# A two-layer graph network on one core: message buffers and update loads in four places instead of two, and a ten-instruction chain for the reciprocal deviation

## The chip, the cores and the metric

The kernel runs on one core of a Trainium2 chip. The metric is the device time in microseconds (us) of one execution; lower is better.

## The reference

50,000 nodes with 128 features pass through two graph layers over 12,500 edges, whose destination indices (`dst`) are sorted. Cut to what matters:

```python
h = jnp.maximum(_layernorm(x, axis=-1), 0.0)
# layer 0
neigh  = segment_sum(h[src], dst, num_segments=N)
u_edge = segment_sum(edge_attr_128, dst, num_segments=N)
hid = relu((neigh + u_edge) @ W1 + b1)
out = hid @ W2 + b2 + h
x = x + _layernorm(out) * gamma + beta
# layer 1
h = jnp.maximum(_layernorm(x, axis=-1), 0.0)
messages = silu(concatenate([h[src], edge_attr_128], axis=1) @ mw1 + mb1)
aggregated = segment_sum(messages, dst, num_segments=N)
updated = silu(concatenate([h, aggregated], axis=1) @ uw1 + ub1) @ uw2 + ub2
x = x + (h + updated)
```

## The kernel before

Everything is done in groups of 896 rows (`GR`, seven tiles of 128). There are 56 groups of nodes (DENSE), 14 groups of edges gathered by source (SRC) and the same 14 groups of edges gathered by destination (DST). The program is a software pipeline written out by hand: every engine runs its own `step(t)` for each tick, and in tick `s` the group `q = s` enters, while groups that entered earlier are at later steps. The 84 entering groups are ordered SRC and DENSE in turn (ticks 0 to 27), four DENSE, DST and DENSE in turn (ticks 32 to 59), and 24 DENSE.

Each group needs three layer normalisations: of x, of layer 0's output, and of x after layer 0. VectorE (DVE in the rows) takes their statistics (`pair_stats`, L268), and once in a tick one chain of small instructions (`chain`, 128x21 elements each) turns the statistics of three groups into `rstd` and `minus_mean_rstd` by a magic-number start and three Newton steps. The chain's instructions stand between the other instructions of VectorE's tick (`chain(t, k)`, k from 0 to 11); number 11 (L1158) is the one that ScalarE (ACT) waits for before its seven L876 activations.

A DENSE group's own end is: transpose of h on TensorE (L1039), copy to SBUF by VectorE (`h1T`, L1246), the matmul with UW (L1080), silu on ScalarE (L932), a second matmul (L1028), and the addition by VectorE (`y`, L1239), stored by SyncE's queue (L724). In a SRC tick VectorE also runs a scan over the columns (L280) that makes the segment sums; it reads what TensorE's L1087 transposed. In the DST ticks ScalarE's `hidden` activations (L888) and TensorE's L997 and L1008 are layer 0's two-layer network.

Layer 1's messages start at tick 64 (`MSG0`), message group n at tick 64 + n, beside the DENSE groups: SyncE loads its operands (L737, L738), GpSimd (POOL) overwrites gathered rows with seven indirect DMAs one tick later (L848), TensorE multiplies (L1100, L1101), ScalarE applies silu into `VT[n % 2]` (L961), VectorE scans in tick 69 + n (L280), and SyncE loads the scan's mask (L743) and stores messages (L747) and sums (L751):

```python
first = 0.0 if n == 0 else SUM[(n - 1) % 2][:, GR - 1:GR]
return dve.tensor_tensor_scan(SUM[n % 2][:], MASK[n % 2][:], values, first, ALU.mult, ALU.add)
```

Mask, messages and sums have two buffers each, so scan n waits until the store of sum n - 2 has landed, and a load of mask n until scan n - 2 is done.

The update (tick 90 on, 14 groups) loads three operands per group (`update_sync`, L414, L417, L420), multiplies (L457, L458), applies silu (L442), transposes h and multiplies again (L469, L473), adds (L432), and scatters the rows to `out` with seven indirect DMAs of GpSimd (L493). Its first two operands have two buffers; the second is read until L473's group is done, so a load waits for the result two groups back. SyncE's queue is in order: an instruction that waits holds all behind it.

## Time and profile before

| | us |
|---|---|
| median of 3 runs (1399.58 to 1414.09) | 1400.82 |
| the profiled execution | 1409.93 |
| its span in the trace | 1408.1 |
| VectorE busy | 1009.4 |
| ScalarE busy | 852.8 |
| TensorE busy | 845.9 |
| GpSimd busy | 734.3 |

The profiled execution took 1.8 us more than its span. No engine is busy for the whole span; each stage of the pipeline has its own limit, so the busy totals say little, and the rows further down are read by stage.

### The profile page before, as it was taken

Reading aid. Unit: us, or ns where it says so; the run is one execution under the profiler, and the core shown is the slowest. Engines: PE = TensorE matmul, PEld = TensorE weight load, DVE = VectorE, ACT = ScalarE, POOL = GpSimd, SP = SyncE. Lnnn points to the kernel's source line nnn. Section 1 sums busy time; section 2 is a strip of 40 time slices with the busy share of each in tenths; the row PEclk is TensorE's granted clock in tenths of the full one; section 3 lists DMA queues with packets and bytes.
Section 4 is the critical chain, followed back from the end, with each engine's and each line's share of the span. In section 5 each row is a group of like instructions: output and inputs, shape, how many; then the busy total and the mean of one; then the engine's idle time right before and its main releaser. Section 6 shows DMA issues by size and latency. Waiting matters only on the chain. (4 is left out here: it accounts for less than half of the span.)

```text
span 1408.1 us, 14305 instructions
## 1 busy us (share of the span) xinstructions
PE 845.9 (60%) x3726; PEld 529.7 (38%) x3726; DVE 1009.4 (72%) x2596; ACT 852.8 (61%) x1948; POOL 734.3 (52%) x794
## 2 busy tenths in 40 slices
PE   1124423423347998898989538665564767777772
PEld 1012212312224666464646324342342434433431
DVE  4786788787789989999998999766566879300000
ACT  1477567756679888888888778654554767300000
POOL 5787556676115776777776008534434000056654
PEclk9997666765568999999999667887777879978776
DMA  5456435444434223342524245534534331434440
GB/s 155 108 163 151 135 120 168 152 149 125 150 110 136 65 95 134 108 168 100 177 97 153 99 164 170 184 132 152 188 126 171 131 131 53 144 134 149 152 139 31
DMA packets 74480, 189.01 MB, mean 134 GB/s; under 512 B 19981, under 2 KB 22918, under 8 KB 74396
## 3 DMA queue, kind: packets, MB, share of 16 engines
q1 hardware_dynamic: 55580, 168.57, 35.0%
q0 software_dynamic: 18816, 19.51, 5.3%
q8 instruction: 30, 0.49, 0.1%
q14 instruction: 54, 0.44, 0.1%
HBM read 104.12 MB, written 90.22 MB: 138 GB/s over the span
## 5 line engine op out<-in xcount | busy, mean ns | idle before, releaser
L876 ACT ACTIVATE work<-x_in,minus_mean_rstd,rstd 128x128 f32<-128x128 f32 x588 | 234.9, 481 | 175.0 <-DVE minus_mean_rstd L1158 175.0
L796 POOL DMA_INDIRECT x_in<-in_x,gather_index x196 | 231.5, 1181 | 58.6 <-issue 58.6
L1080 PE MATMUL ps<-h1T,UW 128*128 128x512 f32 x224 | 133.5, 732 | 178.3 <-DVE h1T L1246 178.3
L949 ACT ACTIVATE h<-x,minus_mean_rstd,rstd 128x128 f32<-128x128 f32 x588 | 234.6, 483 | 0.0
L897 ACT ACTIVATE work<-work,minus_mean_rstd,rstd 128x128 f32<-128x128 f32 x588 | 234.2, 481 | 0.0
L1039 PE MATMUL ps<-ident,h 128*128 128x128 f32 x392 | 65.6, 318 | 213.3 <-ACT h L949 212.9
L386 POOL TENSOR_TENSOR sink<-ones 1x1 f32<-1x1 f32 x84 | 22.6, 269 | 266.1 <-ACT work L876 125.0
L268 DVE BATCH_NORM_STATS2 stats<-x_in 128x6 f32<-128x256 f32 x336 | 141.1, 423 | 12.7 <-DMA x_in<-in_x,gather_index 12.7
L932 ACT ACTIVATE silu<-ps,UB 128x896 f32<-128x896 f32 x56 | 56.1, 1003 | 154.8 <-PE ps L1080 146.5
L268 DVE BATCH_NORM_STATS2 stats<-work 128x6 f32<-128x256 f32 x336 | 140.8, 420 | 0.0
L1080 PEld LDWEIGHTS ps<-h1T,UW 128*128 128x128 f32 x224 | 48.8, 240 | 237.1 <-DVE h1T L1246 198.1
L829 POOL DMA_INDIRECT map_value<-slot_of_node_scratch,map_index x98 | 120.5, 1230 | 32.6 <-issue 32.6
L1039 PEld LDWEIGHTS ps<-ident,h 128*128 128x128 f32 x392 | 53.3, 164 | 218.5 <-ACT h L949 218.5
L848 POOL DMA_INDIRECT msg_h<-h_dst_scratch,gather_index x98 | 115.3, 1177 | 31.0 <-issue 31.0
L813 POOL DMA_INDIRECT slot_of_node_scratch<-map_value,map_index x98 | 108.4, 1106 | 27.8 <-issue 27.8
L268 DVE BATCH_NORM_STATS2 stats<-x 128x6 f32<-128x256 f32 x336 | 119.3, 418 | 2.9
L432 DVE TENSOR_TENSOR y<-ps,x_in 128x896 f32<-128x896 f32 x14 | 15.3, 1091 | 143.7 <-PE ps L473 143.7
L997 PE MATMUL ps<-uT,W 128*128 128x512 f32 x224 | 98.7, 563 | 26.7 <-ACT hidden L888 26.7
L493 POOL DMA_INDIRECT out<-y,gather_index x98 | 96.6, 986 | 33.2 <-issue 33.2
L1024 PE MATMUL ps<-h,ident 128*128 128x512 f32 x224 | 113.4, 634 | 0.0
L1028 PEld LDWEIGHTS ps<-UW,silu 128*128 128x128 f32 x784 | 104.9, 206 | 19.2 <-issue 5.5
L1028 PE MATMUL ps<-UW,silu 128*128 128x128 f32 x784 | 104.0, 288 | 0.9 <-ACT silu L932 0.9
(109 smaller groups left out, 1638.5 us busy)
## 6 DMA issues: line engine op xcount, KB each, us to landing
x_in<-in_x SPq DMA_DIRECT2D x56, 448.0 KB, 4.8
out<-y SPq DMA_DIRECT2D x56, 448.0 KB
same_key_row<-same_key_scratch SPq DMA_DIRECT2D x28, 448.0 KB, 6.0
sumT_scratch<-sumT SPq DMA_DIRECT2D x28, 448.0 KB, 4.8
uT<-sumT_scratch SPq DMA_DIRECT2D x28, 448.0 KB, 5.2
e_in<-in_e SPq DMA_DIRECT2D x14, 448.0 KB, 4.0
eT_scratch<-hidden SPq DMA_DIRECT2D x14, 448.0 KB, 2.6
vT_scratch<-vT SPq DMA_DIRECT2D x14, 448.0 KB, 3.6
```

The costliest lines, as they stand in the source:

```text
L268: return dve.bn_stats(st[:, which, 2 * j:2 * j + 2, :].rearrange("p t k -> p (t k)"), paired(rows, j))
L796: pool.indirect_dma_start(out=X[(s + 3) % 4][:, u, :], out_offset=None, in_=x, in_offset=bass.IndirectOffsetOnAxis(ap=IX[n % 2][:, u:u + 1 ...
L813: pool.indirect_dma_start(out=slot_d, out_offset=bass.IndirectOffsetOnAxis(ap=MX[n % 2][:, u:u + 1], axis=0), in_=MV[n % 2][:, u:u + 1], i ...
L829: pool.indirect_dma_start(out=MV[n % 2][:, u:u + 1], out_offset=None, in_=slot_d, in_offset=bass.IndirectOffsetOnAxis(ap=MX[n % 2][:, u:u ...
L848: pool.indirect_dma_start(out=MH[n % 4][:, u, :], out_offset=None, in_=hd_d, in_offset=bass.IndirectOffsetOnAxis(ap=IX[n % 2][:, u:u + 1], ...
L876: ins = act.activation(W[s % 4][:, u, :], X[s % 4][:, u, :], ACT.Relu, bias=nb[:, 0, u:u + 1], scale=rs[:, 0, u:u + 1])
L897: ins = act.activation(W[(s - 2) % 4][:, u, :], W[(s - 2) % 4][:, u, :], ACT.Identity, bias=nb[:, 1, u:u + 1], scale=rs[:, 1, u:u + 1])
L949: ins = act.activation(H1[q % 2][:, u, :], Z[q % 4][:, u, :], ACT.Relu, bias=nb[:, 2, u:u + 1], scale=rs[:, 2, u:u + 1])
L1024: pe.matmul(PS[2][:, lo:hi], ID[:], flat(H1[(s - 6) % 2])[:, lo:hi], start=False, stop=False, skip_group_check=True)
L1028: ins = pe.matmul(PS[2][:, u * P:(u + 1) * P], S1[n % 2][:, u, :], U2[:], start=False, stop=True, skip_group_check=True)
L1039: ins = pe.transpose(PS[0][:, u * P:(u + 1) * P], H1[(s - 5) % 2][:, u, :], ID[:])
L1080: ins = pe.matmul(PS[0][:, lo:hi], UW[:, 0, :], flat(HT[number(s - 5) % 2])[:, lo:hi], start=True, stop=True)
```

## The change

Three things are edited. The stage of the messages gets four places each for messages (`MT`), masks (`MMASK`) and sums (`MSUM`), the added ones in buffers that other stages have finished with (`h1T_dst`, `uT`, `hidden`); its mask is loaded at two ticks after the message enters instead of four. The update gets four places for its first two operands (`UA`, `UHT`), the added ones in `sumT` and `vT`. The chain has ten instructions instead of twelve: one Newton step with a changed constant and one step of third order take the place of three Newton steps. The parts of the diff left out give the semaphores four places and replace the buffers' names in the matmuls.

```diff
@@ -41,7 +41,8 @@
 EPS = 1e-5
 FAR = 1 << 17
 MAGIC = 1597463007.0
-CHAIN = 12
+CHAIN = 10
+NEWTON = (3 / 8) ** 0.2
 PAIRS = (G + 1) // 2
 
 SRC, DST, DENSE = "src", "dst", "dense"
@@ -247,6 +248,9 @@
         HALVES = ((0, 512), (512, GR))
         MH = tiles("msg_h", 4)
         MQ = [E[0], E[1], *tiles("msg_eT", 2)]
+        MT = [VT[0][:], VT[1][:], HTD[0][:], HTD[1][:]]
+        MMASK = [MASK[0][:], MASK[1][:], UT[0][:], UT[1][:]]
+        MSUM = [SUM[0][:], SUM[1][:], HD[:, 2, :], HD[:, 3, :]]
 
         def message(t, back=0):
 
...
@@ -390,7 +394,9 @@
             return t.at(lambda q: q - UPD0, back), t.s - back - UPD0, 0 <= t.s - back - UPD0 < NG
 
 
-        UA, UHT, UZ = UT, HTD, X
+        UA = [UT[0][:], UT[1][:], SUM[0][:], SUM[1][:]]
+        UHT = [HTD[0][:], HTD[1][:], VT[0][:], VT[1][:]]
+        UZ = X
         US, UY = HT, Y
         UPS = [(PS[1], PS[3]), (PS[0], PS[2])]
 
@@ -403,18 +409,15 @@
             if not there:
                 return
             if n == 0:
-                sp.wait_ge(hid_mm, HC * NG)
                 sp.wait_ge(h_done, NQ)
                 sp.wait_ge(x_beta, NQ)
-                for k in range(2):
-                    sp.wait_ge(msum_stored[k], 16 * (NG // 2))
-                    sp.wait_ge(htd_stored[k], 16 * (NG // 2))
-            if n >= 2:
-                sp.wait_ge(um_done, i - 1)
-            sp.dma_start(UA[n % 2][:], sum_d[1, i]).then_inc(ua_in[n % 2], 16)
-            if n >= 2:
-                sp.wait_ge(uy_mm, i - 1)
-            sp.dma_start(UHT[n % 2][:], ht_d[i]).then_inc(uh_in[n % 2], 16)
+                sp.wait_ge(msum_done, NG)
+            if n >= 4:
+                sp.wait_ge(um_done, i - 3)
+            sp.dma_start(UA[n % 4], sum_d[1, i]).then_inc(ua_in[n % 4], 16)
+            if n >= 4:
+                sp.wait_ge(uy_mm, i - 3)
+            sp.dma_start(UHT[n % 4], ht_d[i]).then_inc(uh_in[n % 4], 16)
             if n >= 4:
                 sp.wait_ge(uy_done, i - 3)
             sp.dma_start(UZ[n % 4][:], group_rows(zd_d, i * GR)).then_inc(uz_in[n % 4], 16)
...
@@ -736,19 +739,21 @@
                         sp.wait_ge(mm_done, i - 3)
                     sp.dma_start(MH[n % 4][:], group_rows(hs_d, i * GR)).then_inc(hs_in[n % 4], 16)
                     sp.dma_start(flat(MQ[n % 4]), et_d[i]).then_inc(qm_in[n % 4], 16)
-                i, n, there = message(t, 4)
+                i, n, there = message(t, 2)
                 if there:
-                    if n >= 2:
-                        sp.wait_ge(msum_done, i - 1)
-                    sp.dma_start(MASK[n % 2][:], mask_d[bass.ds(i * GR, GR)].partition_broadcast(P)).then_inc(mmask_in[n % 2], 16)
+                    if n == 0:
+                        sp.wait_ge(hid_mm, HC * NG)
+                    if n >= 4:
+                        sp.wait_ge(msum_done, i - 3)
+                    sp.dma_start(MMASK[n % 4], mask_d[bass.ds(i * GR, GR)].partition_broadcast(P)).then_inc(mmask_in[n % 4], 16)
                 i, n, there = message(t, 4)
                 if there:
                     sp.wait_ge(msg_done, i + 1)
-                    sp.dma_start(mt_d[i], VT[n % 2][:]).then_inc(msg_stored[n % 2], 16)
+                    sp.dma_start(mt_d[i], MT[n % 4]).then_inc(msg_stored[n % 4], 16)
                 i, n, there = message(t, 6)
                 if there:
                     sp.wait_ge(msum_done, i + 1)
-                    sp.dma_start(sum_d[1, i], SUM[n % 2][:]).then_inc(msum_stored[n % 2], 16)
+                    sp.dma_start(sum_d[1, i], MSUM[n % 4]).then_inc(msum_stored[n % 4], 16)
                 update_sync(sp, t)
 
             def meet():
...
@@ -955,10 +960,12 @@
                     act.wait_ge(mm_done, i + 1)
                     if n < 2:
                         act.wait_ge(vt_stored[n % 2], 16 * (NG // 2))
+                    elif n < 4:
+                        act.wait_ge(htd_stored[n % 2], 16 * (NG // 2))
                     else:
-                        act.wait_ge(msg_stored[n % 2], t.at(lambda q: 16 * ((q - MSG0) // 2), 3))
-                        act.wait_ge(msum_done, i - 1)
-                    act.activation(VT[n % 2][:], PS[3][:, 0:GR], ACT.Silu, bias=MB[:, 0:1], scale=1.0).then_inc(msg_done, 1)
+                        act.wait_ge(msg_stored[n % 4], t.at(lambda q: 16 * ((q - MSG0) // 4), 3))
+                        act.wait_ge(msum_done, i - 3)
+                    act.activation(MT[n % 4], PS[3][:, 0:GR], ACT.Silu, bias=MB[:, 0:1], scale=1.0).then_inc(msg_done, 1)
                 update_act(act, t)
 
             run(act, step, -1, TICKS, loops)
@@ -1145,15 +1152,18 @@
                     ins = dve.tensor_scalar(var, st[:, :, 0:G, 2], 1.0 / D, EPS, ALU.mult, ALU.add)
                 elif k == 1:
                     ins = dve.tensor_scalar(r.bitcast(I32), var.bitcast(I32), -0.5, MAGIC, ALU.mult, ALU.add)
-                elif k < 11:
-
-                    if k % 3 == 2:
-                        ins = dve.tensor_tensor(a, r, r, ALU.mult)
-                    elif k % 3 == 0:
-                        ins = dve.scalar_tensor_tensor(out=b, in0=var, scalar=-0.5, in1=a, op0=ALU.mult, op1=ALU.mult)
-                    else:
-                        ins = dve.scalar_tensor_tensor(out=rs[:] if k == 10 else r, in0=b, scalar=1.5, in1=r,
-                                                       op0=ALU.add, op1=ALU.mult)
+                elif k in (2, 5):
+                    ins = dve.tensor_tensor(a, r, r, ALU.mult)
+                elif k == 3:
+                    ins = dve.scalar_tensor_tensor(out=b, in0=var, scalar=-0.5 * NEWTON, in1=a, op0=ALU.mult, op1=ALU.mult)
+                elif k == 4:
+                    ins = dve.scalar_tensor_tensor(out=r, in0=b, scalar=1.5 * NEWTON, in1=r, op0=ALU.add, op1=ALU.mult)
+                elif k == 6:
+                    ins = dve.tensor_tensor(b, var, a, ALU.mult)
+                elif k == 7:
+                    ins = dve.scalar_tensor_tensor(out=a, in0=b, scalar=-10 / (8 * NEWTON ** 3), in1=b, op0=ALU.add, op1=ALU.mult)
+                elif k == 8:
+                    ins = dve.scalar_tensor_tensor(out=rs[:], in0=a, scalar=15 / (8 * NEWTON), in1=r, op0=ALU.add, op1=ALU.mult)
                 else:
                     ins = dve.scalar_tensor_tensor(out=nb[:], in0=st[:, :, 0:G, 1], scalar=-1.0, in1=rs[:], op0=ALU.mult, op1=ALU.mult)
                 ins.then_inc(chain_done, 1)
...
@@ -1203,8 +1213,8 @@
                 for j in range(PAIRS):
                     if exists(s - 2):
                         stats = pair_stats(dve, ST[s % 2], 1, W[(s - 2) % 4], j)
-                    if j < 3:
-                        chain(t, 9 + j)
+                    if j == 0:
+                        chain(t, 9)
                     if j == 3 and exists(s - 4):
                         dve.wait_ge(mul_done, t.at(lambda q: q + 1, 4))
                         dve.wait_ge(x_beta, t.at(lambda q: q + 1, 4))
@@ -1224,12 +1234,14 @@
                 i, n, there = message(t, 5)
                 if there:
                     dve.wait_ge(msg_done, i + 1)
-                    dve.wait_ge(mmask_in[n % 2], t.at(lambda q: 16 * ((q - MSG0) // 2 + 1), 5))
+                    dve.wait_ge(mmask_in[n % 4], t.at(lambda q: 16 * ((q - MSG0) // 4 + 1), 5))
                     if n >= 1:
                         dve.wait_ge(msum_done, i)
-                    if n >= 2:
-                        dve.wait_ge(msum_stored[n % 2], t.at(lambda q: 16 * ((q - MSG0) // 2), 5))
-                    segment_sums(dve, n, VT[n % 2][:]).then_inc(msum_done, 1)
+                    if n < 4:
+                        dve.wait_ge(agg_mm, HC * NG)
+                    else:
+                        dve.wait_ge(msum_stored[n % 4], t.at(lambda q: 16 * ((q - MSG0) // 4), 5))
+                    segment_sums(dve, n, MSUM, MMASK, MT[n % 4]).then_inc(msum_done, 1)
 
                 if is_kind(s - 7, DENSE):
                     n = number(s - 7)
```

**VectorE in one message tick.** Of a tick in this stage before, the end of the chain and what follows it; the chain's instructions write `chain`, `rstd` and `minus_mean_rstd`:

```order
L1198 TENSOR_TENSOR work<-work,gamma_row 128x896
L1151 TENSOR_TENSOR chain<-chain 128x21
L268 BN_STATS stats<-work 128x6
L1153 SCALAR_TENSOR_TENSOR chain<-chain 128x21
L268 BN_STATS stats<-work 128x6
L1155 SCALAR_TENSOR_TENSOR rstd<-chain 128x21
L268 BN_STATS stats<-work 128x6
L1158 SCALAR_TENSOR_TENSOR minus_mean_rstd<-stats,rstd 128x21
```

The same place in the changed kernel:

```order
L1208 TENSOR_TENSOR work<-work,gamma_row 128x896
L1166 SCALAR_TENSOR_TENSOR rstd<-chain 128x21
L272 BN_STATS stats<-work 128x6
L1168 SCALAR_TENSOR_TENSOR minus_mean_rstd<-stats,rstd 128x21
L272 BN_STATS stats<-work 128x6 x3
```

Two chain instructions are gone, and `minus_mean_rstd` stands behind one statistics instruction instead of three.

**SyncE's queue in one message tick.** Before, with buffer numbers, from the loads of message 12 on:

```order
L737 DMA msg_h_0<-h1_src_scratch 128x896 [waits msg_mm]
L738 DMA e_in_0<-eT_scratch 128x896
L743 DMA same_key_row_0<-same_key_scratch 128x896 [waits msg_sums_done]
L747 DMA msgT_scratch<-vT_0 128x896 [waits msg_done]
L751 DMA sumT_scratch<-sumT_0 128x896 [waits msg_sums_done]
```

Now:

```order
L740 DMA msg_h_0<-h1_src_scratch 128x896 [waits msg_mm]
L741 DMA e_in_0<-eT_scratch 128x896
L748 DMA uT_0<-same_key_scratch 128x896 [waits msg_sums_done]
L752 DMA msgT_scratch<-vT_0 128x896 [waits msg_done]
L756 DMA sumT_scratch<-hidden 128x896 [waits msg_sums_done]
```

The row is of the same five DMAs; the mask that is loaded belongs to a later message than before and goes to another buffer.

**SyncE's queue in the update.** Before, the loads of the third and the fourth group:

```order
L414 DMA uT_0<-sumT_scratch 128x896 [waits upd_u_mm]
L417 DMA h1T_dst_0<-h1T_dst_scratch 128x896 [waits upd_y_mm]
L420 DMA x_in_2<-x1_dst_scratch 128x896
L414 DMA uT_1<-sumT_scratch 128x896 [waits upd_u_mm]
L417 DMA h1T_dst_1<-h1T_dst_scratch 128x896 [waits upd_y_mm]
L420 DMA x_in_3<-x1_dst_scratch 128x896
```

Now:

```order
L417 DMA sumT_0<-sumT_scratch 128x896
L420 DMA vT_0<-h1T_dst_scratch 128x896
L423 DMA x_in_2<-x1_dst_scratch 128x896
L417 DMA sumT_1<-sumT_scratch 128x896
L420 DMA vT_1<-h1T_dst_scratch 128x896
L423 DMA x_in_3<-x1_dst_scratch 128x896
```

Their waits on TensorE are gone; from the fifth group on the waits stand, and are for results four groups back.

## Rows read from the trace of the kernel before

**Rows 1.** Head of the page.

```profile
span 1408.1 us, 14305 instructions
```

**Rows 2.** Stages by windows: busy us (x instructions) per engine, TensorE's granted clock, DMA share, GB/s.

```profile
456.00:783.00 327.00, 288.37 (x1558) 191.72 (x1556) 298.83 (x799) 281.18 (x633) 240.49 (x243) 0.99 0.36 121
884.00:1156.00 272.00, 167.76 (x629) 96.38 (x627) 188.12 (x435) 148.70 (x333) 87.69 (x92) 0.78 0.44 154
1234.00:1408.20 174.20, 104.72 (x397) 59.50 (x395) 15.28 (x14) 12.09 (x12) 101.80 (x125) 0.75 0.36 122
```

**Rows 3.** Waits: engine and line, releaser, total us, times, longest.

```profile
ACT work L876 <- DVE minus_mean_rstd L1158: 175.0, 49, 12.2
...
DVE sumT L280 <- DMA sumT_scratch<-sumT: 74.5, 12, 8.1
DVE sumT L280 <- issue: 68.9, 14, 8.4
```

**Rows 4.** VectorE's order of time in message ticks: start, duration, [idle before <-releaser].

```profile
1006.48 0.17 DVE L1151 TENSOR_TENSOR chain<-chain 128x21 f32<-128x21 f32 x1
1006.57 0.42 DVE L268 BATCH_NORM_STATS2 stats<-work 128x6 f32<-128x256 f32 x1
1006.92 0.16 DVE L1153 SCALAR_TENSOR_TENSOR chain<-chain 128x21 f32<-128x21 f32 x1
...
1007.76 0.16 DVE L1158 SCALAR_TENSOR_TENSOR minus_mean_rstd<-stats,rstd 128x21 f32<-128x21 f32 x1
...
1018.55 2.13 DVE L280 TENSOR_TENSOR_SCAN sumT<-same_key_row,sumT,vT 128x896 f32<-128x896 f32 x1 [7.85 <-DMA sumT_scratch<-sumT]
...
1040.12 2.08 DVE L280 TENSOR_TENSOR_SCAN sumT<-same_key_row,sumT,vT 128x896 f32<-128x896 f32 x1 [8.03 <-DMA sumT_scratch<-sumT]
```

**Rows 5.** SyncE's queue in the same tick.

```profile
1031.92 0.44 SPq L751 DMA_DIRECT2D sumT_scratch<-sumT  x1
```

**Rows 6.** TensorE in the same tick.

```profile
1022.71 3.35 PE L1080 MATMUL ps<-h1T,UW 128*128 128x512 f32 x4 [8.29 <-DVE h1T L1246]
...
1032.11 1.72 PE L1028 MATMUL ps<-UW,silu 128*128 128x128 f32 x14
```

**Rows 7.** Page, costliest groups: POOL's gathers of the messages; then that line's durations.

```profile
L848 POOL DMA_INDIRECT msg_h<-h_dst_scratch,gather_index x98 | 115.3, 1177 | 31.0 <-issue 31.0
L848 POOL DMA_INDIRECT msg_h<-h_dst_scratch,gather_index x98: 992/997/3032, 841.7 to 1085.2; - x98
```

**Rows 8.** Update stage: the first and 13th addition of VectorE.

```profile
1234.19 1.09 DVE L432 TENSOR_TENSOR y<-ps,x_in 128x896 f32<-128x896 f32 x1 [11.87 <-PE ps L473]
...
1377.26 1.09 DVE L432 TENSOR_TENSOR y<-ps,x_in 128x896 f32<-128x896 f32 x1 [10.50 <-PE ps L473]
```

**Rows 9.** Update stage: TensorE's first and last piece of one group.

```profile
1237.89 2.05 PE L457 MATMUL ps<-h1T_dst,UW 128*128 128x512 f32 x2 [3.74 <-DMA h1T_dst<-h1T_dst_scratch]
...
1244.91 1.73 PE L473 MATMUL ps<-UW,h1T 128*128 128x128 f32 x14
```

**Rows 10.** Update stage: POOL's first scatter of the 13th and of the 14th group.

```profile
1379.16 1.01 POOL L493 DMA_INDIRECT out<-y,gather_index  x1 [0.48 <-issue]
...
1388.52 1.00 POOL L493 DMA_INDIRECT out<-y,gather_index  x1 [0.16 <-issue]
```

**Rows 11.** DST ticks: the wait of VectorE, then that of ScalarE.

```profile
671.20 1.09 DVE L1239 TENSOR_TENSOR y<-ps,x 128x896 f32<-128x896 f32 x1 [1.60 <-PE ps L1028]
680.20 2.80 ACT L876 ACTIVATE work<-x_in,minus_mean_rstd,rstd 128x128 f32<-128x128 f32 x7 [2.06 <-DVE minus_mean_rstd L1158]
```

**Rows 12.** SRC ticks of two kinds: VectorE's scan, and TensorE's L1080 ahead of it.

```profile
163.14 2.13 PE L1080 MATMUL ps<-h1T,UW 128*128 128x512 f32 x4 [1.97 <-DVE h1T L1246]
172.76 2.08 DVE L280 TENSOR_TENSOR_SCAN sumT<-same_key_row,sumT,ps 128x896 f32<-128x896 f32 x1 [7.24 <-issue]
...
247.97 1.77 PE L1080 MATMUL ps<-h1T,UW 128*128 128x512 f32 x4 [1.96 <-DVE h1T L1246]
254.34 2.08 DVE L280 TENSOR_TENSOR_SCAN sumT<-same_key_row,sumT,ps 128x896 f32<-128x896 f32 x1 [3.99 <-issue]
```

34 lines of the change are left out of this document (17 added, 17 removed).

## The prediction

> **What bounds the kernel now.** I read the page's head first: a span of 1408.1 us [rows 1] against 1409.93 us for that execution, so 1.8 us lie around the span. The median of three runs, 1400.82, is 9.1 us less than that execution. VectorE is the busiest engine, but with 1009.4 us of 1408.1 it has to wait somewhere, so the next view is the windows by stage [rows 2] and then the waits by name [rows 3].
>
> The stage of the messages, 14 ticks in 272 us, has VectorE busy for 188.1 us: 83.9 us idle. The list of waits puts 74.5 us of that on one thing, the scan L280 waiting for the store of an earlier sum [rows 3]. VectorE's order of time shows how: two scans start 21.57 us apart and the second waited 8.03 us, so VectorE alone would need 13.54 us per tick [rows 4]. The store it waits for was issued at 1031.92, 8.2 us before the scan [rows 5], because SyncE's queue stood at L737 until TensorE had finished the message matmuls, and these stand behind L1080, which waited for `h1T` at the end of VectorE's own previous tick [rows 6]. It is a closed ring: VectorE's end of tick, TensorE, the store, the scan.
>
> In the update stage nothing is busy for long. From the first addition at 1234.19 to the end at 1408.1 are 173.9 us. Additions 1 and 13 are 143.07 us apart, 11.92 us for each of the twelve steps [rows 8]. Of that, TensorE waits about 3.7 us for `h1T_dst` and works 8.75 us, much of it at the lower clock level [rows 9].
>
> In the DST ticks (window 456 to 783) TensorE is granted 0.99 of its clock and is busy 288.4 of 327 us [rows 2]; the ring there goes from `minus_mean_rstd` through ScalarE and TensorE to the addition L1239 and back to the chain [rows 11]. In the SRC ticks the scan waits for TensorE's transposes [rows 12].
>
> **The change, part by part.**
>
> *Message stage.* With four places scan n waits for the store of sum n - 4. A store is issued 9.2 us after the end of a tick of VectorE (1031.92 against L1080's start at 1022.71, the moment `h1T` was ready) and lands some 8 us later; the scan that needs the place comes more than two ticks, at least 27 us, after that. So the wait is gone, not shortened. What would be late next is the mask: it is loaded in the same row of the queue, two places ahead of the store, one tick before its scan, and would come about as late as the store does; but it is moved two ticks forward and has four places too. Moving it costs nothing in the queue: the same five DMAs stand in the same row per tick, and its wait on sum n - 4 is met. ScalarE's silu waits for a message store four back, also met. Then VectorE's own 13.54 us are next, against TensorE: from `h1T` at 1022.71 to the end of L1028 at 1033.83 are 11.1 us, and then VectorE still has L1239 and L1246, 2.1 us, so TensorE's ring is 13.2 us even with the low clock it has here [rows 6]. Two chain instructions take 0.09 us each (1006.48 to 1006.57) [rows 4], so the tick becomes 13.36 us. 14 x 13.36 = 187.0 us for 272.0: **-85.0 us**. Bounds: no slower ring, 85; if TensorE's ring sets the tick and is up to 2 us longer than VectorE's, 14 x 2 less, 57.
>
> *Chain, VectorE-bound ticks.* 28 ticks of the SRC stage and 12 dense ticks outside the others are back to back on VectorE in their second half: 40 x 0.18 = **-7.2 us**. The tail after the messages, where chain instructions stand next to each other, **-1.5 us** (eight ticks of about 0.2).
>
> *Chain, DST ticks.* The last chain instruction moves from 1007.76 to where the tenth stood, 1006.92 in this tick: 0.84 us earlier [rows 4]. In the DST ring ScalarE waited 2.06 us for it, and VectorE 1.60 us at L1239 [rows 11]; both waits have room for 0.84, and VectorE's own work in the pair shrinks by 0.36. So each pair of ticks gets 0.84 shorter. The first pairs (ticks 32 to 38) are bound by TensorE and ScalarE passing `hidden` to each other, and gain nothing; 10 pairs are left: **-8.4 us** (0 to -15).
>
> *Update.* Loads are now two more groups ahead. Loads of groups 3 and 4 lose their waits, and from then on a load is asked for four results back, so the 3.7 us are hidden. What is next is GpSimd: the scatters of two groups that had no wait start 9.36 us apart (1379.16 and 1388.52) [rows 10]. TensorE's 8.75 us, with the low clock in it, fit below that. First scatter 1.90 us after the addition (1377.26 to 1379.16), 13 x 9.36 = 121.7, and 19.6 from the last group's first scatter to the end of the span: 143.2 us for 173.9, **-30.7 us**. If TensorE stayed the bound at 11 us or more, the gain would be 10 or less; that is the other end.
>
> *SRC ticks, the term against.* The scan there waited either 3.99 or 7.24 us, and the difference is TensorE's clock: 4 pieces of L1080 took 1.77 us at 2.4 GHz and 2.13 us with the low level setting in, and all up to the scan took 6.4 and 9.6 us [rows 12]. Over 14 waits the total is 68.9 us [rows 3], 4.9 each, so roughly three in ten are of the long kind. Both kinds show a pause of 1.96 us of TensorE before L1080, after the transposes that ScalarE's L949 released. L949 follows `minus_mean_rstd`, so these transposes start 0.84 us earlier, while L1080 still waits for VectorE, which gains only 0.36 us over the same way: the pause grows to about 2.45 us. The long kind already occurs beside a pause of 1.96, so I expect more of it: ten of 13 scans long, 10 x 7.24 + 3 x 3.99 = 84 us against 13 x 4.9 = 64: **+20 us** (bounds: none long, -12; all long, +30).
>
> Sum: -85.0 - 7.2 - 1.5 - 8.4 - 30.7 + 20 = -112.8 us. Span 1295.3, with 1.8 around it **1297 us**. I don't take off the 9.1 us by which the profiled execution lies above the median: I take these to be such long waits, which the term above counts.
>
> *A rule weighed.* GpSimd's gathers in the message stage take 0.997 us in the middle, but up to 3.03 us [rows 7]; the longest start beside VectorE instructions with two SBUF inputs. The Trainium skill, "SBUF — State Buffer", section "Who interferes with whom", says that a VectorE instruction with two SBUF inputs contends with a GpSimd instruction that reads SBUF. The row agrees. By it a VectorE without pauses would hold GpSimd up more often; what that would come to is the second rival.
>
> **Rivals.**
> 1. *The clock in the SRC ticks doesn't change.* For it: the pause grows by only half a us. Then the gain is 132.8 us: 1277 us from the profiled execution, 1268 from the median. Against it: the two kinds lie close together already.
> 2. *The message ticks end on another engine.* GpSimd's seven gathers take 7 x 1.177 + 31.0 / 14 = 10.5 us per group now [rows 7], while VectorE is idle a third of the time. With VectorE always busy, the scan, the pair L1195 and L1198, L1191 and L1217 can each hold one gather back, by up to 2.04 us (3.032 - 0.992). Four such holds of 1 us each make 14.5 us, 1.1 over VectorE's tick: +15 us; with TensorE at the low level somewhat more. Against it: a group's gathers have more than a tick to spare before TensorE reads them. Some 1300 to 1325 us.
> 3. *Slower than before: TensorE falls to the low level in the DST ticks.* Price: its 288.4 us busy there would double, +288 less the 38.6 us that it now stands idle in that window, about +250: 1547 us. It gets slower than before once over 104 / 250, four tenths, of that stage runs at the low level. Against it: 0.99 granted with pauses that the change only shortens.
> 4. *The change doesn't do what it says*: a store or mask that still arrives late in the message ticks. It would leave the tick near 17 us: about 1345.
>
> **Chances.** Forecast 0.50 (1285 to 1312), rival 1 0.28 (1265 to 1280), rival 2 0.17, rival 3 0.02, rival 4 0.03. A range of 1265 to 1318 holds about 8 in 10 with the bounds of the terms and the 9 us between execution and median. This kernel's runs differ by up to 1%, so a change within 1% could not be told from none. All cases but the third are faster by over 1%: faster 0.97, same 0.01, slower 0.02.
>
> **What would show it.** Scans in the message stage 13.4 us apart with no wait on `sumT_scratch`; update scatters 9.4 us apart and no TensorE wait on `h1T_dst_scratch`; DST pairs of 23.0 us and ScalarE's wait there near 1.2 us; the pause before L1080 in SRC ticks near 2.45 us and most scans there waiting over 7 us. I am wrong if GpSimd's gathers or TensorE end the message tick, or if the pause in the SRC ticks grows and the waits stay at 4 us.

## The result, and the profile after

| | before | changed |
|---|---|---|
| median, us (lowest to highest) | 1402.42 (1399.58 to 1414.09) | 1298.02 (1292.71 to 1298.08) |
| the profiled execution, us | 1409.93 | 1297.97 |
| its span, us | 1408.1 | 1296.2 |

The ratio of the times is 0.9244, 95% interval 0.9185 to 0.9302: 7.6% faster, and 1 us from the predicted 1297. The ratios here and further down leave out the executions in a slower state of the chip, such as the one of 1376.26 us among those of `mask_late`; the medians and ranges hold all. The sum came out so well because two of its terms were wrong in opposite directions, and because it started from an execution of before that lies 7.5 us over its median: the two profiled executions differ by 112.0 us, the medians by 104.4. To see the terms, the span is cut into stretches of ticks in both traces. VectorE's addition `x_beta` (L1195 before, L1205 after) runs once in each tick, so the distance between two of its starts is the time of the ticks between; the first addition of the update closes the tail.

| stretch | before, us | after, us | difference | predicted |
|---|---|---|---|---|
| ticks 1 to 29 (SRC and DENSE in turn) | 384.15 | 393.35 | +9.2 | +20 - 5.0 |
| 29 to 39, and 59 to 69 | 234.8 | 231.3 | -3.5 | -2.2 |
| 39 to 59 (DST and DENSE in turn) | 237.8 | 229.3 | -8.5 | -8.4 |
| 69 to 83 (the message ticks) | 271.5 | 186.7 | -84.8 | -85.0 |
| 83 to the first addition of the update | 78.8 | 85.0 | +6.2 | -1.5 |
| update, to the end of the span | 173.9 | 143.2 | -30.7 | -30.7 |

**Waits.** Two rows of the list, for those of [rows 3]; the scan's 74.5 us on the store of a sum has no row any more:

```profile
ACT work L881 <- DVE minus_mean_rstd L1168: 157.4, 45, 11.7
...
DVE sumT L284 <- issue: 80.1, 13, 8.7
```

**Stages.** The windows of the changed kernel answer to [rows 2]: span of the window, then busy us (x instructions) of PE, PEld, DVE, ACT and POOL, the granted clock, the DMA share, GB/s.

```profile
456.00:782.00 326.00, 296.93 (x1601) 197.94 (x1602) 297.99 (x764) 290.74 (x655) 229.87 (x250) 0.99 0.37 127
881.30:1068.00 186.70, 151.37 (x628) 89.49 (x627) 184.77 (x408) 148.20 (x332) 102.66 (x92) 0.92 0.64 220
1119.00:1296.20 177.20, 113.07 (x513) 72.87 (x511) 20.72 (x19) 21.45 (x30) 102.01 (x126) 0.81 0.42 146
```

In the middle row VectorE is busy 184.77 of 186.70 us, where it was idle for 83.9 us. The message scans follow their predecessors at once, 13.4 us apart, where [rows 4] had 21.57 and a wait of 8.03:

```profile
980.60 2.07 DVE L284 TENSOR_TENSOR_SCAN hidden<-uT,hidden,h1T_dst 128x896 f32<-128x896 f32 x1
...
994.02 2.07 DVE L284 TENSOR_TENSOR_SCAN sumT<-same_key_row,hidden,vT 128x896 f32<-128x896 f32 x1
```

TensorE's copy-bound wait there is 3.37 us now for 8.29 in [rows 6], and its last piece (L1035) starts 8.5 us after the first, ends at 1008.3, and is not waited for:

```profile
998.12 2.02 PE L1087 MATMUL ps<-h1T,UW 128*128 128x512 f32 x4 [3.37 <-DVE h1T L1258]
...
1006.61 1.72 PE L1035 MATMUL ps<-UW,silu 128*128 128x128 f32 x14
```

**GpSimd beside a VectorE that never rests.** The page's group of the message gathers, for the 1177 ns of [rows 7]:

```profile
L853 POOL DMA_INDIRECT msg_h<-h_dst_scratch,gather_index x98 | 125.3, 1279 | 28.2 <-issue 27.6
```

The mean grew by 102 ns, 0.7 us per group of seven. (7 x 1279 + 28 200 / 14) ns = 11.0 us per group, below the 13.4 of the tick, so gathers were held up more, as the second rival has it, and nothing came of it. The Trainium skill, "SBUF — State Buffer", section "Who interferes with whom", says that VectorE instructions with two SBUF inputs contend with GpSimd instructions that read SBUF. The trace agrees: the median gather is as before (999 ns for 997), and all 21 gathers over 1.6 us overlap such an instruction, as the 14 of before do. In every second tick one starts with the addition `x_beta` (L1205, from 988.03) and one with the scan (from 994.02):

```profile
988.05 2.96 POOL L853 DMA_INDIRECT msg_h<-h_dst_scratch,gather_index  x1 [0.30 <-issue]
...
994.24 2.71 POOL L853 DMA_INDIRECT msg_h<-h_dst_scratch,gather_index  x1 [0.15 <-issue]
```

No run changes this overlap alone, and the DMA queues are busier too (share 0.64 for 0.44), so the cause is argued from the trace and not shown by a run.

**Update.** Two of VectorE's additions and GpSimd's first scatters of two neighbouring groups, for [rows 8] and [rows 10]:

```profile
1193.12 1.09 DVE L435 TENSOR_TENSOR y<-ps,x_in 128x896 f32<-128x896 f32 x1 [8.25 <-DMA out<-y,gather_index]
1202.49 1.09 DVE L435 TENSOR_TENSOR y<-ps,x_in 128x896 f32<-128x896 f32 x1 [8.27 <-DMA out<-y,gather_index]
```

```profile
1239.17 1.00 POOL L496 DMA_INDIRECT out<-y,gather_index  x1 [0.16 <-issue]
...
1248.53 1.01 POOL L496 DMA_INDIRECT out<-y,gather_index  x1 [0.16 <-issue]
```

The releaser of the addition is no longer TensorE's L473 but the scatter of the group two back: the stage is bound by GpSimd, 9.36 us per group. (The two pieces in [rows 9] stand next to each other in TensorE's queue but belong to neighbouring groups: L457 to the third, L473 to the second.)

**DST ticks**, for [rows 11]: the addition waits 1.20 us for 1.60, ScalarE 1.02 for 2.06, and the addition comes every 22.82 us in the steady pairs.

```profile
651.90 1.09 DVE L1251 TENSOR_TENSOR y<-ps,x 128x896 f32<-128x896 f32 x1 [1.19 <-PE ps L1035]
674.72 1.09 DVE L1251 TENSOR_TENSOR y<-ps,x 128x896 f32<-128x896 f32 x1 [1.20 <-PE ps L1035]
```

```profile
659.87 2.80 ACT L881 ACTIVATE work<-x_in,minus_mean_rstd,rstd 128x128 f32<-128x128 f32 x7 [1.02 <-DVE minus_mean_rstd L1168]
```

**SRC ticks**, for [rows 12]: two scans, then TensorE ahead of each.

```profile
198.68 2.08 DVE L284 TENSOR_TENSOR_SCAN sumT<-same_key_row,sumT,ps 128x896 f32<-128x896 f32 x1 [4.22 <-issue]
229.80 2.08 DVE L284 TENSOR_TENSOR_SCAN sumT<-same_key_row,sumT,ps 128x896 f32<-128x896 f32 x1 [8.54 <-issue]
```

```profile
186.66 1.75 PE L1046 MATMUL ps<-ident,h 128*128 128x128 f32 x7 [14.88 <-ACT h L954]
...
192.31 1.77 PE L1087 MATMUL ps<-h1T,UW 128*128 128x512 f32 x4 [2.41 <-DVE h1T L1258]
194.02 0.55 PE L385 MATMUL ps<-bias_parts,ones 3*128 3x512 bf16 x2
194.49 1.77 PE L1031 MATMUL ps<-h,ident 128*128 128x512 f32 x4
196.10 1.73 PE L1035 MATMUL ps<-UW,silu 128*128 128x128 f32 x14
197.66 0.93 PE L1094 MATMUL ps<-ident,work 128*128 128x128 f32 x7
...
213.43 1.75 PE L1046 MATMUL ps<-ident,h 128*128 128x128 f32 x7 [14.84 <-ACT h L954]
...
219.11 3.35 PE L1087 MATMUL ps<-h1T,UW 128*128 128x512 f32 x4 [2.44 <-DVE h1T L1258]
222.40 0.92 PE L385 MATMUL ps<-bias_parts,ones 3*128 3x512 bf16 x2
223.26 3.35 PE L1031 MATMUL ps<-h,ident 128*128 128x512 f32 x4
226.40 2.54 PE L1035 MATMUL ps<-UW,silu 128*128 128x128 f32 x14
228.78 0.93 PE L1094 MATMUL ps<-ident,work 128*128 128x128 f32 x7
```

The five pieces from L1087 on take 6.3 us at 2.4 GHz and 10.6 us mostly at 1.2 GHz, behind equal pauses of 2.41 and 2.44 us. These pauses did not lower the clock: in both ticks TensorE was at the low level ahead of them (granted clock 0.50 from 186.6 to 189.9 and from 213.4 to 216.7), behind a much longer idleness of 14.8 us; the seven transposes L1046 take 1.75 us in both and 0.98 at the high level (at 1093.5, in the tail). What differs is when the high level came back: by the granted clock at 190.4, inside the pause, in the first tick, and only at 228.0, in L1035, in the second. The scan waits for the last of the five pieces, L1094, and takes over the difference: 4.2 or 8.5 us. The last twelve of the 14 scans wait 79.8 us; before they waited 62.8.

**The tail.** In one tick behind the messages TensorE, after a pause of 2.89 us, falls to the low level, and the next addition waits 3.41 us:

```profile
1097.41 2.32 PE L1087 MATMUL ps<-h1T,UW 128*128 128x512 f32 x4 [2.89 <-DVE h1T L1258]
1099.66 0.92 PE L385 MATMUL ps<-bias_parts,ones 3*128 3x512 bf16 x2
1100.52 3.35 PE L1031 MATMUL ps<-h,ident 128*128 128x512 f32 x4
...
1143.84 2.04 PE L460 MATMUL ps<-h1T_dst,UW 128*128 128x512 f32 x2 [3.69 <-DMA h1T_dst<-h1T_dst_scratch]
```

The second group of the update starts at the low level too (2.04 us); before, the same piece behind a wait of 3.75 us took 1.10. The kernel before has a low burst in its tail too (L1080 took 3.35 us behind a pause of 4.06), but one that no addition waits for. Of the 6.2 us, 3.4 are the wait above and 2.8 the longer wait of the update's first addition (14.71 for 11.87).

### The profile page after: what moved, and what is told of

Read it like the earlier page. It is cut to its first block and busy times, and to the rows that moved or that the text cites. A ratio compares the mean times of both kernels' runs of the same rounds, so it can differ in the third digit from the quotient of the medians.

```text
span 1296.2 us, 14130 instructions
## 1 busy us (share of the span) xinstructions
PE 830.9 (64%) x3726; PEld 528.7 (41%) x3726; DVE 986.7 (76%) x2420; ACT 853.2 (66%) x1948; POOL 722.4 (56%) x794
## 5 line engine op out<-in xcount | busy, mean ns | idle before, releaser
L801 POOL DMA_INDIRECT x_in<-in_x,gather_index x196 | 221.9, 1132 | 59.3 <-issue 59.3
L1087 PE MATMUL ps<-h1T,UW 128*128 128x512 f32 x224 | 131.5, 722 | 114.2 <-DVE h1T L1258 114.2
L1046 PE MATMUL ps<-ident,h 128*128 128x128 f32 x392 | 65.6, 318 | 203.6 <-ACT h L954 203.1
L272 DVE BATCH_NORM_STATS2 stats<-x_in 128x6 f32<-128x256 f32 x336 | 141.2, 424 | 13.5 <-DMA x_in<-in_x,gather_index 13.4
L853 POOL DMA_INDIRECT msg_h<-h_dst_scratch,gather_index x98 | 125.3, 1279 | 28.2 <-issue 27.6
L1046 PEld LDWEIGHTS ps<-ident,h 128*128 128x128 f32 x392 | 53.2, 164 | 208.8 <-ACT h L954 208.8
L834 POOL DMA_INDIRECT map_value<-slot_of_node_scratch,map_index x98 | 114.2, 1166 | 33.0 <-issue 33.0
L818 POOL DMA_INDIRECT slot_of_node_scratch<-map_value,map_index x98 | 115.9, 1182 | 27.8 <-issue 27.8
L272 DVE BATCH_NORM_STATS2 stats<-work 128x6 f32<-128x256 f32 x336 | 126.0, 416 | 0.0
L1087 PEld LDWEIGHTS ps<-h1T,UW 128*128 128x128 f32 x224 | 48.3, 237 | 172.4 <-DVE h1T L1258 133.8
L1031 PE MATMUL ps<-h,ident 128*128 128x512 f32 x224 | 118.2, 657 | 0.0
L1035 PEld LDWEIGHTS ps<-UW,silu 128*128 128x128 f32 x784 | 107.2, 210 | 18.9 <-issue 7.3
L1035 PE MATMUL ps<-UW,silu 128*128 128x128 f32 x784 | 105.6, 291 | 0.0
```

The source lines that it names most:

```text
L272: return dve.bn_stats(st[:, which, 2 * j:2 * j + 2, :].rearrange("p t k -> p (t k)"), paired(rows, j))
L801: pool.indirect_dma_start(out=X[(s + 3) % 4][:, u, :], out_offset=None, in_=x, in_offset=bass.IndirectOffsetOnAxis(ap=IX[n % 2][:, u:u + 1 ...
L818: pool.indirect_dma_start(out=slot_d, out_offset=bass.IndirectOffsetOnAxis(ap=MX[n % 2][:, u:u + 1], axis=0), in_=MV[n % 2][:, u:u + 1], i ...
L853: pool.indirect_dma_start(out=MH[n % 4][:, u, :], out_offset=None, in_=hd_d, in_offset=bass.IndirectOffsetOnAxis(ap=IX[n % 2][:, u:u + 1], ...
L1031: pe.matmul(PS[2][:, lo:hi], ID[:], flat(H1[(s - 6) % 2])[:, lo:hi], start=False, stop=False, skip_group_check=True)
L1035: ins = pe.matmul(PS[2][:, u * P:(u + 1) * P], S1[n % 2][:, u, :], U2[:], start=False, stop=True, skip_group_check=True)
```

## The experiments

Two questions: are the parts as independent as the sum took them to be, and what makes the SRC ticks longer? The table of stretches above was made for every kernel, from one profiled execution of each. "12 scans wait" below is the sum of the waits of the last twelve scans of the SRC ticks, and "long" counts those of the last ten that waited over 7 us.

**First, the parts alone.** `chain_only` is the kernel before with the new chain; `places_only` the changed kernel with the old chain; `message_places_only` leaves the update's loads in two places as well:

```diff
-CHAIN = 12
+CHAIN = 10
...
-                    if j < 3:
-                        chain(t, 9 + j)
+                    if j == 0:
+                        chain(t, 9)
```

> The kernel before with the ten-instruction chain alone; buffers, masks and update as before. Theory A (the parts are independent, and the shorter chain is what costs time in the SRC ticks): SRC ticks +9.4 us as in the changed kernel, the DST pairs -8.5, the other VectorE-bound ticks and the tail -3.5, message ticks unchanged because their scan waits for a store: about -3 us, 1400 us, the same as before, with the scans of the SRC ticks waiting 80 us in 12 as in the changed kernel, not 63, and the pause of TensorE ahead of its matmul with UW 2.4 us. Rival B (the longer waits in the SRC ticks come from the new places, for instance from buffers that lie elsewhere): the chain's own gain is undisturbed, -17 us, 1385 us, pause 2.4 us and waits near 63 us.

> The changed kernel with the old chain of twelve instructions. Theory A: the SRC ticks are as in the kernel before (-9.4 against the changed kernel), the DST pairs +8.5, the VectorE-bound ticks +3.5, the message ticks 14 x 0.22 = +3: about 1304 us. Message ticks 13.6 us apart, update steps 9.36. Rival B: the SRC ticks keep the longer waits and carry the two instructions as well: 1304 + 15 = 1319 us.

> The kernel before with only the message stage's four places and the earlier mask; old chain, update's loads in two places. Theory A (parts independent): places_only plus the update's 30.7 us: about 1335 us; the update's steps stay at 11.9 us. Rival (the update's lost time came from the message stage's tail, the transfers of which overlap the first loads): the update is shorter too, below 1325 us. The stretch between the last message tick and the update's first addition tells whose the 6.2 us are that it became longer: about 85 us if the message stage's places cause it, 79 us if the update's early loads do.

| | median, us | ratio to before (95%) | ticks 1 to 29 | 12 scans wait | long | 69 to 83 | tail | update |
|---|---|---|---|---|---|---|---|---|
| before | | | 384.2 | 62.8 | 4 | 271.5 | 78.8 | 173.9 |
| chain_only | 1403.48 | 1.0005 (0.9979 to 1.0031) | 393.1 | 79.4 | 7 | 269.1 | 81.2 | 170.9 |
| places_only | 1293.19 | 0.9208 (0.9175 to 0.9241) | 377.4 | 56.4 | 2 | 189.0 | 81.8 | 143.4 |
| message_places_only | 1324.12 | 0.9420 (0.9382 to 0.9459) | 380.8 | 59.5 | 3 | 188.8 | 81.9 | 171.7 |
| changed | 1298.02 | 0.9244 (0.9185 to 0.9302) | 393.4 | 79.8 | 7 | 186.7 | 85.0 | 143.2 |

The shorter chain alone is worth nothing: what it saves in the DST and dense ticks (229.3 for 237.8 in 39 to 59, as in the changed kernel), it pays in the SRC ticks (393.1 for 384.2) and the tail. Where the places are there it seems to cost 5 us (places_only against the changed kernel), though the intervals of the two overlap. So rival B, that the places lengthen the SRC ticks, is out: with the old chain and the new places they are the shortest of all. The places of the messages bring 82.7 us in their ticks, those of the update 28.3 more in its stage; these terms add. Both kernels with the old chain came out 11 us below their expectations: these took the SRC ticks of the one profiled execution of before (384 for 377 and 381) and the longer tail of the changed kernel (85 for 82). The tail is 2 to 3 us longer with either part alone and 6 with both; but in mask_late below, which has both, it is 82.3, as TensorE there stayed at the high level behind the same pause (2.88 us for 2.89). So about 3 of the 6 us come and go with the clock of one burst.

**Second, the mask's place in the queue.** The edit, on the changed kernel:

```diff
-                i, n, there = message(t, 2)
+                i, n, there = message(t, 4)
                 if there:
                     if n == 0:
```

> The changed kernel, but the mask is loaded at four ticks after the message enters, as before, instead of two; all the four places stay. Theory A (the mask stands in the same row of SyncE's queue as the store that was late, so it is as late): the scan waits some 6 to 8 us for the mask in each message tick, which take 19 to 21 us: 14 x 6 = about +80 us, 1375 us; the places without the earlier load are worth almost nothing in this stage. Rival (the places alone are what counts, the mask lands in time): 1298 us.

Measured: 1345.11 us (1343.31 to 1376.26), ratio 0.9576 (0.9533 to 0.9619). Message ticks take 237.2 us, 16.9 each in the mean, so the four places without the earlier mask bring 34 of 85 us; not "almost nothing", but the smaller part. The SyncE queue and the scan in this kernel:

```profile
994.04 0.43 SPq L748 DMA_DIRECT2D uT<-same_key_scratch  x1
994.99 0.48 SPq L756 DMA_DIRECT2D sumT_scratch<-sumT  x1
```

```profile
1000.71 2.08 DVE L284 TENSOR_TENSOR_SCAN hidden<-uT,sumT,h1T_dst 128x896 f32<-128x896 f32 x1 [6.08 <-issue]
```

The scan starts 6.7 us after its mask's load was issued. The mask comes as late as the ring sends it, but a little earlier in the row than the store, and it takes a median of 6.3 us to land; ten scans wait 3.1 to 6.1 us, 50 us in all, not 6 to 8 each, and the last four don't wait. The mean is the tick of 17 us that the fourth rival named.

**Third, what keeps TensorE's clock low in the SRC ticks.** `late_in_src` puts the last chain instruction back behind the third statistics instruction in these ticks; `filled_pause` gives TensorE something to do in its pause; `padded_early` adds two small VectorE instructions per tick, meant to make the ticks as long as with the old chain while the pause stays. The edits, each on the changed kernel:

```diff
-                    if j == 0:
+                    if j == (2 if s < 30 else 0):
                         chain(t, 9)
```

```diff
+                if is_kind(s - 5, DENSE) and s < 30:
+                    for _ in range(2):
+                        pe.matmul(PS[3][:, 0:512], ID[:], W1[:], start=True, stop=True)
                 if is_kind(s - 5, DENSE):
                     pe.wait_ge(ht_done, t.at(lambda q: number(q) + 1, 5))
```

```diff
+                if s < 30:
+                    for p in range(2):
+                        dve.tensor_tensor(PADS[:, 2 * (s % 2) + p], CR[:, 0:21], CR[:, 0:21], ALU.mult)
                 update_vector(dve, t)
```

> The changed kernel, with the last chain instruction (which ScalarE and, behind it, TensorE's transposes wait for) two statistics instructions later in the ticks 0 to 29 alone; still ten instructions, and early in all other ticks. Theory A (it is the place of the last chain instruction, not the number of instructions, that lengthens TensorE's pause ahead of the matmul with UW from 1.96 to 2.4 us, and the longer pause is what brings the low clock): the pause is 1.9 to 2.0 us again, the waits of the scans in the SRC ticks fall from 80 to about 60 us, most of them of the kind of 4.0, and the SRC ticks keep the saving of two instructions, so 372 to 379 us for ticks 1 to 29 where the changed kernel has 393: 1298 - 17 = 1281 us (1277 to 1284). Rival (the low clock comes with the chain's length or with how close together the ticks are): waits stay at 80 us, 1298 us.

> The changed kernel, but TensorE runs two extra matmuls of 128x512 (results not used, about 0.45 us each by the 1.77 us that four take at the high level) ahead of its wait for the copy of h in the dense part of the ticks 0 to 29; the last chain instruction stays early. Theory A (TensorE's idle stretch of 2.4 us is what lowers its clock): 1.5 us of idleness are left, less than the 1.96 of the kernel before, the low clock goes away in these ticks and the scans wait 4.0 to 4.2 us in nearly all of them: 80 us of waits become about 50, 1298 - 28 = 1270 us (1268 to 1280). Rival B (the low level has another cause, and TensorE's queue is merely longer by the extra work): long waits stay and grow by up to 0.9 us each, 1298 to 1310 us.

> The changed kernel with two small VectorE instructions of 128x21 added at the end of each of the ticks 0 to 29 (results not used), so that a pair of ticks takes as long as with twelve chain instructions while the last chain instruction stays early and TensorE's pause stays at 2.4 us. late_in_src has left open whether the low clock goes with the pause (its pause was 1.77 us, yet 6 of 12 scans waited over 8 us) or with the distance of the bursts (26.8 us with short waits against 27.15 in places_only, where 2 of 12 were long). Theory C (the distance decides): most waits 4.0 to 4.2, their sum about 60 us for 80, ticks 1 to 29 in some 378 to 384 us for 393, about 1286 us. Theory A (the pause decides): waits stay at 80 us and the padding is added, 28 x 0.18 = +5: 1303 us.

| | median, us | ratio to before (95%) | ticks 1 to 29 | TensorE's pause | 12 scans wait | long |
|---|---|---|---|---|---|---|
| changed | 1298.02 | 0.9244 (0.9185 to 0.9302) | 393.4 | 2.4 | 79.8 | 7 |
| late_in_src | 1291.77 | 0.9186 (0.9156 to 0.9215) | 388.3 | 1.77 | 72.9 | 5 |
| padded_early | 1296.68 | 0.9231 (0.9192 to 0.9271) | 392.2 | 2.6 | 74.1 | 7 |
| filled_pause | 1272.55 | 0.9055 (0.9027 to 0.9084) | 365.0 | 0 to 0.5 | 51.5 | 0 |

Filling the pause takes the long waits away altogether and 25.5 us off the median. TensorE and the scan of one such tick in filled_pause:

```profile
231.74 1.70 PE L1063 MATMUL ps<-ident,e_in 128*128 128x128 f32 x7
233.23 3.10 PE L1086 MATMUL ps<-W,ident 128*128 128x512 f32 x4
236.17 1.67 PE L1090 MATMUL ps<-h1T,UW 128*128 128x512 f32 x4
```

```profile
242.44 2.08 DVE L284 TENSOR_TENSOR_SCAN sumT<-same_key_row,sumT,ps 128x896 f32<-128x896 f32 x1 [4.42 <-issue]
```

I had mis-sized the filler: the two matmuls took 3.10 us in this tick and 2.10 to 3.62 over the ticks, not 0.9, one instruction of the program being two of the row's four, and part of them at the low level. So 0.5 us of idleness was left at most, and none from 180 us on, where I expected 1.5; the short waits grew from 4.2 to at most 4.7. TensorE still comes to these ticks at the low level (L1063's seven transposes take 1.70 us, as in the long ticks above), and the high level comes back while the filler runs, in time for L1090. That is shown; how much of the pause may stay is not.

The other two say that the pause's length alone does not tell it. With 1.77 us, shorter than the 1.96 of the kernel before, half of the last ten scans are still long:

```profile
189.56 1.77 PE L1087 MATMUL ps<-h1T,UW 128*128 128x512 f32 x4 [1.77 <-DVE h1T L1258]
216.36 3.35 PE L1087 MATMUL ps<-h1T,UW 128*128 128x512 f32 x4 [1.77 <-DVE h1T L1258]
```

padded_early has seven, as without the padding. It restored only half of the length, though: a scan with a short wait starts 26.95 us after the one ahead of it, for 26.77 in the changed kernel and 27.15 in places_only; and its pause grew to 2.6. What speaks against theory C (the distance of the bursts alone decides) is rather filled_pause, where five scans from 107 us on stand 26.8 us apart and none is long. Theory A has the sign right (2 to 4 long with 1.96 us and the old chain, 6 or 7 with 2.4 or more), and misses on late_in_src: it expected 1281 us there and 60 us of waits. Something besides the pause counts, and it is regular: in the changed kernel the waits go two long and one short, again and again, in late_in_src one long and one short. What decides in a single tick stays open.

**Fourth, the scan's path.** The transposes L1094 need `work`, which ScalarE has ready at 220.2 in the long tick shown above, and `hidden`, at 220.9; they stand in TensorE's queue behind L385, L1031 and L1035, whose result VectorE wants only after its scan. `transposes_first` moves the block, `first_filled` has the filler too, and `before_first` is the kernel before with the move alone:

```diff
+                if is_kind(s - 1, SRC):
+                    pe.wait_ge(et_out, t.at(lambda q: number(q) + 1, 1))
+                    pe.wait_ge(h_done, t.at(lambda q: q + 1, 1))
...
                 if is_kind(s - 6, DENSE):
                     n = number(s - 6)
...
-                if is_kind(s - 1, SRC):
-                    pe.wait_ge(et_out, t.at(lambda q: number(q) + 1, 1))
-                    pe.wait_ge(h_done, t.at(lambda q: q + 1, 1))
...
```

> The changed kernel with one block of TensorE's step moved: the seven transposes that the scan of the SRC ticks waits for stand ahead of the dense group's last matmuls (bias, h, silu) instead of behind them. Nothing else is changed. Theory (the clock costs time here only because these transposes stand behind a burst of up to 10.4 us; their own inputs, written by ScalarE at 220.1 and 220.9, are there before the first matmul with UW ends at 222.4): the scan waits for that matmul and the transposes alone, 1 to 2.5 us instead of 4.2 to 8.7, whatever the clock: 12 x 2 = 24 us of waits for 80, about 1298 - 56 = 1242 us (1236 to 1255). Rival (what moves behind is waited for next: the addition of y in the same tick, or ScalarE becomes the bound of a pair of ticks): half of it at most, 1270 us.

> transposes_first and filled_pause together: transposes ahead of the dense group's last matmuls, and two extra matmuls in TensorE's pause. If the order alone takes the burst off the scan's path, the clock matters only for the 1.8 to 3.35 us of the matmul with UW, and the filler gives 12 x 1 us at most or, queued ahead of it, costs as much: within 12 us of transposes_first (1230 to 1255). If the burst still bounds the tick, the filler gives its 25 us again.

> The kernel before with only the seven transposes of the SRC ticks ahead of the dense group's last matmuls; nothing of the change. If the scan's waits of 63 us there are TensorE's burst as in the changed kernel, about 40 of them go: 1404 - 40 = 1364 us, ratio 0.971. Rival (with the old chain TensorE's burst is mostly at the high level, so that only the short waits of 4.0 us are there to win, and ScalarE's wait for the last chain instruction takes their place): 1385 us or more.

| | median, us | ratio to before (95%) | ticks 1 to 29 | 12 scans wait |
|---|---|---|---|---|
| before_first | 1372.94 | 0.9764 (0.9723 to 0.9805) | 348.1 | 26.5 |
| transposes_first | 1243.45 | 0.8855 (0.8821 to 0.8888) | 339.5 | 25.4 |
| first_filled | 1229.32 | 0.8748 (0.8714 to 0.8782) | 325.4 | 10.8 |

In transposes_first TensorE's clock is low in such a tick as before (L1039, the former L1031, takes 3.35 us), but only L1095 and the transposes are on the scan's path:

```profile
199.77 3.35 PE L1095 MATMUL ps<-h1T,UW 128*128 128x512 f32 x4 [2.41 <-DVE h1T L1258]
202.92 1.70 PE L1029 MATMUL ps<-ident,work 128*128 128x128 f32 x7
204.56 0.92 PE L385 MATMUL ps<-bias_parts,ones 3*128 3x512 bf16 x2
205.41 3.35 PE L1039 MATMUL ps<-h,ident 128*128 128x512 f32 x4
```

```profile
204.72 2.08 DVE L284 TENSOR_TENSOR_SCAN sumT<-same_key_row,sumT,ps 128x896 f32<-128x896 f32 x1 [2.79 <-issue]
```

54.6 us off the changed kernel's median, as expected within 2. On the kernel before the move was worth some 30 us, between the two theories: the scans wait 36 us less in the SRC ticks, and its tail is longer (85.3 for 78.8), with the old chain and the old places, so that the tail's 6 us need neither. It also shows that the pause is not all: behind pauses of 1.92 to 2.17 us, about those of the kernel before, the matmul with UW ran wholly at the low level (3.35 us) in the last seven of these ticks, and in one of the last ten before. The filler is worth a further 14 us, 2 more than I allowed.

**Fifth, the chain again, and the tail.** `first_filled_old_chain` has twelve instructions instead of ten; `first_filled_tail` runs the filler in the ticks behind the messages as well (`s < 30 or s > MSG0 + NG + 5`).

> first_filled (1229 us) with the old chain of twelve instructions. What the shorter chain is worth where TensorE's clock no longer punishes it: by the terms of the prediction 28 x 0.18 = 5.0 in the SRC ticks, 0.18 in each of the 10 or so VectorE-bound ticks and 0.18 in the message ticks (about 4.5), 8.5 in the DST pairs as measured: about 1229 + 17 = 1246 us. Rival: in the SRC ticks the old chain is as good with the filler as without a shorter pause (here the filler has room), and only the DST and VectorE-bound ticks differ, +12: 1241 us. If the chain brings nothing at all here either, as chain_only did on the kernel before: 1229.

> first_filled with the two extra matmuls also in the ticks after the messages. There the changed kernel lost 6.2 us between the last message tick and the update's first addition (85.0 for 78.8): one burst of TensorE at the low level behind a pause of 2.89 us, and the update's second group at the low level behind a wait of 3.69. Theory (the clock again): the pause is filled, the burst at the high level, 3 to 4 us less, 1225.5 us; the update's part stays, since the extra matmuls are not there. Rival (the pause is not what counts, or the extra matmuls stand on the path from the copy of h to the silu, whose pauses of 1.18 us they nearly fill): the same or up to 2 us more.

Measured: 1259.65 us (1258.34 to 1263.21), ratio 0.8976 (0.8940 to 0.9012), with the old chain; 1227.80 us (1227.12 to 1229.55), ratio 0.8745 (0.8711 to 0.8780), with the filled tail. Where the clock and the burst are off the scan's path, the shorter chain is worth 30 us, more than the 17 I expected. By the stretches of the two profiled executions, 12.8 are in the SRC ticks (325.4 for 338.2), 10.1 in the DST pairs, 4.5 in the dense stretches and 2.4 in the message ticks, and the tail gives 1.9 back. 12.8 over 14 pairs is 0.9 us a pair, which fits the place of the last instruction, 0.84 us earlier, as in the DST pairs, and not the 0.36 us of work; no run separates the two here. The filled tail is shorter, 81.3 us for 84.8, as the theory has it, but the two medians differ by less than their intervals, so for the kernel as a whole this is not shown.

first_filled beats both kernels: 1229.32 us, 12.5% below the kernel before. It is the kernel to keep, with the idle matmuls in it; transposes_first is the one without extra work.

## Why the prediction was right, and where it was not

**Message stage: right in mechanism and size** (-85.0, measured -84.8). The wait on the store went, VectorE became the bound as [rows 4] had it, and neither GpSimd nor TensorE took its place. That the earlier mask would be needed was argued from the queue's order, and mask_late shows it: without it 50 us of the 85 are lost. TensorE's ring had a little more room than the sum gave it: L1087 to the end of L1035 took 10.2 us for the 11.1 there.

**Update: right** (-30.7 and -30.7). GpSimd's 9.36 us per group of [rows 10] set the steps; additions now wait for scatters.

**DST ticks: right** (-8.4, measured -8.5), by nine pairs of 22.8 us and one of 23.9, where ten of 23.0 were expected: a pair gave 1.0 us and not 0.84, and one gave nothing.

**VectorE-bound ticks: right in the dense part** (-3.5 measured for -2.2; the two stretches have 20 ticks, and 20 x 0.18 are 3.6); in the SRC ticks the 5 us of work saved cannot be told from the waits.

**SRC ticks, "+20": the sign was right, the size not.** The waits grew by 17.0 us, and the stretch by 9.2 net where the terms make 15. The step that was mis-sized is "10 x 7.24 + 3 x 3.99". There were fewer long ones, 7 of the last ten, and they were longer, 8.4 to 8.7 us, because TensorE was now at the low level from L1087 on and until L1035, where in the tick of 7.24 us L1080 still ran partly at the high one; the kernel before has one such wait too (8.36). The 68.9 us of [rows 3] hold one scan of the message stage (5.39); the other 13 waited 63.5, which is the 64 that the sum used. And the kernel before has its own spread, as three executions with the old chain took 377.4, 380.8 and 384.2 us here. Against these the new chain's 392.4 to 393.4, in three more, cost 9 to 16 us. The reason given, a longer pause, is right as far as filled_pause goes and incomplete by late_in_src and before_first. And in the changed kernel the pause does not bring the low level, which TensorE already has from its 14.8 us of idleness; it goes with a later return of the high one. Three of the four long waits of the kernel before came about otherwise: in the tick of 7.24 us the granted clock had risen at 161.0, ahead of the pause, and fell at 164.4, behind it.

**The tail, "-1.5": wrong.** It became 6.2 us longer: I counted VectorE's work in it, but one burst of TensorE on the path and the update's second group ran at the low level. It is the clock again, in a place where I had not looked for it; unlike in the SRC ticks TensorE was at the high level ahead of this pause (L1046 0.98 us). Filling the pauses there takes 3.4 us of it away, and the update's slow start stays (L460 1.74 us in first_filled_tail for the 1.10 of before); what brings that one is open.

**The rivals.** The clock of the SRC ticks did change (rival 1), no other engine ended the message ticks (2), the clock in the DST ticks stayed at 0.99 (3), and no store or mask came late (4).

The misses of the SRC ticks and of the tail, -5.8 and +7.7 against the sum, cancelled. So the 1 us between prediction and result is in part luck. So is the start of the sum: of the 9.1 us by which the profiled execution lay above the median the prediction says that they are such long waits, and the executions with the old chain bear this out only for up to 7 us (384.2 for 377.4 and 380.8).

**What the prediction did not see.** The chain was summed as one of three gains (-17.1) with a cost of +20 beside it, so its own net of +3 stood in the text, and chain_only (no difference within 0.3%) bears it out. But the wait of the scan was taken as given. [rows 12] showed that it waited for TensorE's transposes behind a burst that has nothing to do with them; asking why they stand there would have led to 55 us more.

## What to carry to other kernels

When a step of a critical ring is made shorter, look at who then idles longer: here TensorE's pause grew by half a us, its clock came back later more often, and what the shorter chain had gained was spent in waits behind the slower burst. Before paying for such a clock with filler, ask whether the work that is waited for must stand behind the burst at all; a move of seven transposes was worth more than the filler. And when a sum comes out exactly, check it stretch by stretch before believing its terms.

## What the runs showed of the hardware

Behind an idleness of 14.8 us (15.5 in late_in_src) TensorE began its work of every SRC tick of the changed kernel from 120 us on at 1.2 GHz (1.75 us for seven transposes, 0.98 at 2.4). Two such bursts of late_in_src, one pair of ticks apart, have the same second pause of 1.77 us, and behind it one was still at 1.2 GHz (3.35 us for L1087) and one at 2.4 (1.77 us); and behind waits of 3.69 and 3.75 us in the update it was low in one kernel and high in the other. With the pause filled no burst behind it was slow. The filler's four instructions of 512 columns took 1.88 us at the high level in first_filled and 2.10 to 3.62 in filled_pause, where they began at the low one: the pause has to hold the longer time. GpSimd's indirect gathers took 1279 ns in the mean beside a VectorE busy for 99% of the stage, 1177 beside one busy for 69%, with a median of 1.0 us in both.
